# Two depthwise convolutions with group norms: the order of ScalarE's high parts and images of conv 1

## The edit

ScalarE's four high parts of conv 1 go into a function of their own, called before the loop over the images. The waits that protect the high parts' buffer (the zeroing, and conv 1 of two chunks before) go with them. The waits for the places in Z stay in the loop, now ahead of the images alone.

```diff
--- before.py
+++ after.py
@@ -547,22 +547,26 @@
                                          ACT.Identity, bias=rb[:, 1, img:img + 1],
                                          scale=rb[:, 0, img:img + 1]).then_inc(normed[1], 1)
 
+            def high_parts1(n, at):
+
+                rb = RB[:, 0, (n // CPU_) % 2]
+                if n == 0:
+                    act.wait_ge(zeroed, 10)
+                if n >= 2:
+                    wait_apart(act, conv1_done, at(n) - 1)
+                for img in range(NI):
+                    nc.scalar.activation(part(H1, n, 0, img, O1, P1), xs(n, img), ACT.Identity,
+                                         bias=rb[:, 1, img:img + 1],
+                                         scale=rb[:, 0, img:img + 1]).then_inc(hi_done[0], 1)
+
             def normalise1(n, img, at):
 
                 m = NI * at(n)
                 rb = RB[:, 0, (n // CPU_) % 2]
-                if img == 0:
-                    if n == 0:
-                        act.wait_ge(zeroed, 10)
-                    if n >= 2:
-                        wait_apart(act, conv1_done, at(n) - 1)
                 if real(n - 5):
                     act.wait_ge(lo_done[1], m - 5 * NI + img + 1)
                 elif n > 0:
                     act.wait_ge(lo_done[0], m - NI + img + 1)
-                nc.scalar.activation(part(H1, n, 0, img, O1, P1), xs(n, img), ACT.Identity,
-                                     bias=rb[:, 1, img:img + 1],
-                                     scale=rb[:, 0, img:img + 1]).then_inc(hi_done[0], 1)
                 nc.scalar.activation(Z[:, img, :].rearrange("p (c w) -> p c w", c=CC), xs(n, img),
                                      ACT.Identity, bias=rb[:, 1, img:img + 1],
                                      scale=rb[:, 0, img:img + 1]).then_inc(normed[0], 1)
@@ -601,6 +605,8 @@
                 n = t + 1
                 if real(n) and n % CPU_ == 0:
                     act.wait_ge(fin[0], (at(n) // CPU_) * FIN + FIN)
+                if real(t + 1):
+                    high_parts1(t + 1, at)
                 for img in range(NI):
                     if real(t + 1):
                         normalise1(t + 1, img, at)
```

## The computation

```python
# x: (8, 384, 128, 128) f32; all in f32
x = x + conv3x3_depthwise(group_norm(x, G=32), k)                   # padding 1
x = x + conv7x7_depthwise(group_norm(x, G=32), mean_of_4_rotations(weight))   # padding 3
# group_norm: per image and group of 12 channels, (x - mean) / sqrt(var + 1e-5)
```

## Where the time went without the edit

| | |
|---|---|
| time, median of 3 runs | 3089.52 us (3081.84 to 3093.32) |
| profiled execution, its time | 3082.82 us |
| its span | 3081.0 us |
| granted TensorE clock, mean | 0.975 of full speed |
| TensorE matmul busy | 2847.3 us (92%) |
| VectorE busy | 2780.2 us (90%) |
| ScalarE busy | 2161.1 us (70%) |
| GpSimd busy | 2175.2 us (71%) |
| DMA, mean rate | 231 GB/s |
| chain that ended last | VectorE 30%, GpSimd 20%, DMA 16%, issue 13%, TensorE 12%, ScalarE 5% and its queue 3% |

### Its profile

The page is one execution under the profiler, slowest core; times in us unless marked ns, Lnnn a source line. Parts: engine busy times, 40 slices in busy tenths (PEclk is TensorE's granted clock), DMA queues, the critical chain, the costliest instruction groups (busy, mean ns, idle before and its releaser), DMA issues.

```text
span 3081.0 us, 76368 instructions
## 1 busy us (share of the span) xinstructions
PE 2847.3 (92%) x28676; PEld 1814.3 (59%) x28676; DVE 2780.2 (90%) x5244; ACT 2161.1 (70%) x3969; POOL 2175.2 (71%) x2322
## 2 busy tenths in 40 slices
PE   4789999999999999999999999999999999999996
PEld 2456656656656666566565666556566566566563
DVE  6779989999999999999989999999899989999985
ACT  4657767767777777777767777777677767777771
POOL 5657777767777767777767777777677777777773
PEclk9899999999999999999999999999999999999997
DMA  8898888888888888888888888888888888888866
GB/s 251 231 246 235 238 237 231 236 224 234 235 230 239 234 238 227 237 231 238 231 229 233 235 238 233 229 232 227 242 226 234 234 232 230 242 240 228 232 178 171
DMA packets 966560, 712.44 MB, mean 231 GB/s; under 512 B 102958, under 2 KB 904750, under 8 KB 966126
## 3 DMA queue, kind: packets, MB, share of 16 engines
q1 hardware_dynamic: 511534, 383.52, 46.0%
q10 hardware_dynamic: 405504, 201.38, 22.4%
q0 software_dynamic: 49152, 122.65, 16.1%
HBM read 259.73 MB, written 220.81 MB: 156 GB/s over the span
## 4 chain that ended last, share of the span: by engine, by line
DVE 30%; POOL 20%; DMA 16%; issue 13%; PE 12%; ACT 5%; ACTq 3%; SPq 1%; DVEq 0%; POOLq 0%
DMA BT<-H 16%; POOL H L652 15%; PE PS L749 7%; DVE H L476 6%; DVE X L493 6%; DVE BT L516 5%; DVE BN L485 5%; PE PS L782 5%; POOL H L674 3%; ACTq L577 3%; ACT Z L566 2%; POOL BT L666 2%; ACT H L563 2%; DVE X L457 2%; DVE TMP L441 1%
## 5 line engine op out<-in xcount | busy, mean ns | idle before, releaser
L749 PE MATMUL PS<-H,BAND 128*128 128x512 f16 x6912 | 1569.2, 386 | 21.8 <-POOL H L674 10.8
L749 PEld LDWEIGHTS PS<-H,BAND 128*128 128x128 f16 x6912 | 1018.4, 150 | 548.6 <-issue 103.7
L782 PE MATMUL PS<-BT,BAND 118*32 118x512 f16 x21504 | 1262.7, 390 | 64.9 <-issue 40.0
L674 POOL TENSOR_TENSOR H<-Z,H 128x512 f16<-128x512 f32 x768 | 842.4, 1098 | 646.1 <-ACT Z L566 645.3
L782 PEld LDWEIGHTS PS<-BT,BAND 118*32 118x32 f16 x21504 | 766.2, 132 | 514.4 <-issue 167.1
L563 ACT ACTIVATE H<-X,RB 128x512 f16<-128x512 f32 x768 | 621.0, 809 | 439.6 <-DVE H L476 407.0
L652 POOL TENSOR_SCALAR H<-X,RB 128x512 f16<-128x512 f32 x768 | 874.3, 1148 | 65.2 <-DVE RB L447 52.9
L516 DVE COPY BT<-BT 39x4256 f16<-39x4256 f16 x384 | 575.3, 1498 | 142.8 <-DMA BT<-H 132.8
L566 ACT ACTIVATE Z<-X,RB 128x512 f32<-128x512 f32 x768 | 617.6, 804 | 0.0
L546 ACT ACTIVATE Z<-X,RB 128x512 f32<-128x512 f32 x768 | 562.5, 806 | 32.5 <-issue 26.9
L493 DVE SCALAR_TENSOR_TENSOR X<-PS,SC,X 128x512 f32<-128x512 f32 x768 | 528.5, 746 | 24.1 <-PE PS L749 23.3
(11 more groups left out here) (48 smaller groups left out, 399.0 us busy)
## 6 DMA issues: line engine op xcount, KB each, us to landing
X<-in_x SPq DMA_DIRECT2D x768, 256.0 KB, 4.6
out_y<-X ACTq DMA_DIRECT2D x768, 256.0 KB, 6.0
BT<-H POOLq DMA_DIRECT2D x384, 162.1 KB, 4.7
BT<-H POOLq DMA_DIRECT2D x384, 149.6 KB, 4.9
BT<-H SPq DMA_DIRECT2D x576, 99.8 KB
BT<-H SPq DMA_DIRECT2D x384, 62.3 KB
BT<-H SPq DMA_DIRECT2D x192, 83.1 KB
rows<-v_all SPq DMA_DIRECT2D x8, 1638.0 KB, 13.1
```

The costliest lines, as they stand in the source:

```text
L674: g.tensor_tensor(part(H1, n, 1, img, O1, P1), Z[:, img, :].rearrange("p (c w) -> p c w", c=CC), part(H1, n, 0, img, O1, P1), ALU.subtract ...
L749: last = mm(PA[:, ch, :], band[:, j, ws, :], data[:, :, O1 - 1 + j:O1 - 1 + j + W], start=k == 0, stop=k == 3 * K1 - 1)
L782: last = mm(banks2(n)[b * BL:(b + 1) * BL, ch, :], band[:, j, :], rows, start=j == 0, stop=j == K2 - 1, tile_position=(0, b * BL))
```

## Forecast, written ahead of the run

The prediction took TensorE and VectorE to share the limit, tied by a loop through ScalarE and GpSimd. From 3089.52 us it took off 35 us, some 15% of 233 us of recoverable time, for 3055 us, range 3005 to 3100.

## Measured

The kernel now needs 0.79% more time.

The changed kernel takes 3107.46 us (median of 7 runs, 3101.52 to 3129.43) against 3085.8 us before (7 runs; 3089.52 us in the three runs known to the prediction). The ratio is 1.0079, with a 95% interval of 1.0059 to 1.0098: slower by 0.8%, where faster by 1.1% was forecast (3055 us, range 3005 to 3100). The profiled execution after has a time of 3101.52 us, a span of 3099.7 us and a mean granted clock of 0.969; before it was 3081.0 us and 0.975.

What follows compares the result with a forecast made beforehand.

Steps and rivals of the forecast that it cites:

- VectorE and TensorE share the limit, and the loop runs through ScalarE and GpSimd: Steady loop, about 16 us a chunk: TensorE (92% busy) and VectorE (90%) limit it, tied through ScalarE and GpSimd.
- GpSimd's end comes earlier by about 0.9 us a chunk, 170 us in all: GpSimd's low parts of conv 1: at the mean wait about 0.9 us saved a chunk, 170 us over 192 chunks.
- Some 15% of 233 us, 35 us, reach the end: VectorE's gather waits (132.8 us) and copies slowed beside GpSimd (about 100 us): some 15%, 35 us, is recovered.
- Nothing is added: ScalarE's four activations of about 0.8 us each only move ahead of a wait; VectorE's own work doesn't shrink.
- counted GpSimd's low parts from the end of VectorE's first subtraction: From the end of ScalarE's wait, GpSimd's fourth low part ended after about 6.95 us; with images alone, about 5.35 us.
- such a cost elsewhere, for VectorE's copies beside GpSimd: VectorE's copies run beside GpSimd: median 1522 ns against 1261 ns at best, about 100 us over 384 copies.
- The named way to the slower side, the stores' issues between single images: ScalarE's queue: issues delay the last image and squares; 0.2 us a chunk lost gives 3125 us; slower has chance 0.14.

Runs made afterwards that it cites:

- both edits: The changed kernel with GpSimd waiting for VectorE's four low parts ahead of its own, and the stores' issues behind the four images: 3026.69 us, ratio 0.9807.

## Afterwards

### Why the prediction was wrong

The main cause of the slowdown is a collision between two engines that the diff doesn't touch. Writing the high parts first let GpSimd start conv 1's low parts while VectorE was still making conv 2's. Both low parts (an f32 image less its f16 high part) are subtractions of two operands in SBUF, and they hold each other up: VectorE's four took about 3.38 us or more instead of 2.49 us in 71 of 192 chunks, which raised its busy time on that line from 478.1 to 544.3 us. With GpSimd held back until VectorE's four were done, and all else as changed, the line fell back to 478.1 us and the time from 1.0079 to 0.9978 of before; the same wait in the kernel before, where the two hardly overlap, changed nothing (0.9995).

Point by point:

- **"VectorE and TensorE share the limit, and the loop runs through ScalarE and GpSimd."** It held in kind: neither a gain on GpSimd's side nor a loss on VectorE (90% busy) reached the time in full. When GpSimd's added wait took 65.6 us off VectorE's busy time, VectorE's wait for the gather grew by 30.6 us and the profiled span fell by 36.4 us.
- **GpSimd's end comes earlier by about 0.9 us a chunk, 170 us in all.** About right: its wait for images fell by 149.3 us (645.3 to 496.0).
- **Some 15% of 233 us, 35 us, reach the end.** The size came out near in VectorE's rows: its wait for the gather fell by 37.0 us and its copies by 7.7 us. That is luck in part, since the 15% was chosen and not worked out, and what ate the rest wasn't foreseen: GpSimd's other waits grew, by 107.3 us for the scale and shift of conv 2 and by 108.6 us for TensorE to free BT. And it came together with the collision. With GpSimd held back until VectorE was done, the gather's wait was only 6.4 us below that of before (126.4 against 132.8 us), and the time 0.2% below (0.9978, at most 0.9998), not 1.1%.
- **"Nothing is added", with VectorE's own work taken as it was.** This is the step that failed. VectorE's work grew by 66.2 us on line 476, a term that the prediction put at nothing without a reason. It had counted GpSimd's low parts from the end of VectorE's first subtraction, and with images 0.8 us long that puts the first one about 1 us later, when VectorE's third was under way and its fourth still to come; it never asked what VectorE ran beside it. It even counted such a cost elsewhere, for VectorE's copies beside GpSimd. With the missing term the sum is -37.0 - 7.7 + 66.2 = +21.5 us; the two profiled spans differ by +18.7 us and the medians by +21.7 us. These are the largest terms and not all: VectorE's busy time as a whole grew by 48.5 us (2780.2 to 2828.7).
- **The named way to the slower side, the stores' issues between single images.** It had the right sign for the wrong reason. Idle time by issue ahead of the images did appear (80.7 us). But with the stores' issues behind the images the kernel before gained 1.2% (0.9882) and the changed one the same (1.0079 to 0.9964): their place cost as much before the change as after it. Only with the collision taken out did it cost somewhat more in the new order, 1.7% (0.9807 over 0.9978) against 1.2%, a difference about as large as the intervals leave in doubt.

Part of the loss shows on TensorE. Its matmuls were busy for 24.6 us longer after the change (2847.3 to 2871.9 us), at a mean granted clock of 0.969 against 0.975, and GpSimd's added wait brought both back (2852.9 us at 0.974). The first row is of the kernel after, the second of the same with GpSimd held back:

```profile
PE 2871.9 (93%) x28676; PEld 1822.4 (59%) x28676; DVE 2828.7 (91%) x5244; ACT 2197.6 (71%) x3969; POOL 2147.9 (69%) x2322
```

```profile
PE 2852.9 (93%) x28676; PEld 1818.8 (59%) x28676; DVE 2763.1 (90%) x5244; ACT 2196.3 (72%) x3969; POOL 2106.9 (69%) x2322
```

The clock alone isn't the cause: in runs with a granted clock of 0.969 or 0.970 the changed kernel took 3101.52 and 3107.46 us, and with GpSimd held back 3081.73 and 3089.23 us. How much of the collision's price is paid through the clock was not separated.

Four comparisons bound the change itself. As it stands it costs 0.8%, and with the stores last in both kernels it costs 0.8% too (0.9964 over 0.9882). With the collision taken out by the wait it gains 0.2% where the stores stand between the images (0.9978), and 0.8% with the stores last (0.9807 over 0.9882). So without the collision the new order isn't slower, and what it gains depends on where the stores stand.

The Trainium skill, page "SBUF — State Buffer", section "Who interferes with whom", says that a VectorE instruction with two SBUF inputs contends with a GpSimd instruction that reads SBUF, that the pair of ports the two engines share is an exclusive lock, and that issue order decides which of them blocks. The trace agrees: a VectorE subtraction that started 0.11 us behind GpSimd's took 1.58 us against a median of 684 ns, and ended 0.55 us after GpSimd's; where VectorE's started 0.17 us ahead, it kept its 0.68 us and GpSimd's took 1.47 us. One chunk of 76 doesn't fit: VectorE's started 0.15 us ahead by the trace and still took 3.90 us.

What stays open is why the stores' issues cost 1.2% between ScalarE's activations. In the old order ScalarE had hardly any idle time by issue in that place (14.5 us), and in both orders such idle time came up ahead of the squares once the stores stood last (100.5 and 61.0 us), so ScalarE's idle time alone doesn't explain it. The wait for the gather fell by about the same when they moved, 44.5 us in the old order and 37.8 us in the new, which points to when the stores' transfers start beside the gathers; this wasn't tested.

### What to carry to other kernels

Before letting an engine start earlier, look in the timeline at what the engines next to it do in the stretch it moves into, and check above all whether VectorE and GpSimd would both run instructions with two SBUF operands there. When an untouched line gets longer after a reordering, compare its median with its mean: an unmoved median with a larger mean says that a few instructions became much longer, and the overlaps in the timeline show what ran beside them. A wait added for the engine that has slack can then be worth more than the freedom it takes away, as it was here (1.0% to 1.6%).

### What the runs showed of the hardware

- A VectorE subtraction (128x512, f32 and f16 in SBUF, f16 out) and a GpSimd one of the same form took turns when one started in the midst of the other: 1.58 us instead of 0.68 us on VectorE in the chunk shown, 1.53 us instead of 1.09 us on GpSimd. Of 76 such chunks, VectorE's was held up in 71, and in 70 of them it had started 0.06 to 0.19 us after GpSimd's; in the other 5 it had started first or at most 0.03 us after, and kept its 0.68 us. An overlap by the last 0.11 us or less of VectorE's, as in the kernel before, cost neither anything. Without overlap all 768 on VectorE lay between 671 and 695 ns (with both edits):

```profile
L476 DVE TENSOR_TENSOR H<-Z,H x768: 671/683/695, 90.1 to 3010.1; 128x512 f16<-128x512 f32 x192
```

- The blocked time is booked as busy time, not as a wait: VectorE's share went up from 90% to 91% while the kernel got slower, and no wait of VectorE names GpSimd's subtraction.
- ScalarE's high parts beside VectorE's subtractions cost VectorE nothing. In the changed kernel with GpSimd held back, the 396 subtractions with at least 0.3 us of a high part beside them took 681 ns in the mean, and the 331 with none 683 ns.
- The issues of stores on ScalarE's queue can hold up the activations behind them: with one between every two images of 0.8 us there were 80.7 us of idle time by issue in 81 places ahead of the images, and with one behind each pair of high part and image, before, 14.5 us in 16 places. In this chunk of the kernel after, one issue took 1.70 us and the next image started 0.95 us late:

```profile
2108.66 0.82 ACT L570 ACTIVATE Z<-X,RB 128x512 f32<-128x512 f32 x1 [0.71 <-issue]
2108.68 1.70 ACTq L581 DMA_DIRECT2D out_y<-X  x1
...
2110.43 0.82 ACT L570 ACTIVATE Z<-X,RB 128x512 f32<-128x512 f32 x1 [0.95 <-issue]
```
